# Clearing four attention operand tiles on GpSimd at an earlier point: after the last adapter matmul in place of after the last h tile

## The diff under test

GpSimd's `zero` waits for the last update matmul of the first phase (`up_mm` at its full count), the last reader of `b_hi` and `b_lo`, in place of the last `copy_predicated` of VectorE (`h_ready` at its full count). The four clears are the same, and so is all else.

```diff
             def zero():
-                pool.wait_ge(h_ready, ALL)
+                pool.wait_ge(up_mm, ALL)
                 for z in (kbd[0], kbd[1], vbd[0], vbd[1]):
                     pool.memset(z[:].bitcast(F32), 0.0).then_inc(zeroed, 1)
```

## What the kernel has to compute

```python
w = softmax(x @ router_W.T + router_b)                 # 8 experts
a_sum = einsum('bsh,arh->bsr', x, ctx as lora_A)       # rank 64
h = nan_to_num(x + 0.5 * sum_n w[n] * (a_sum @ lora_B[n].T), posinf=1e4, neginf=-1e4)
Q = h @ Wq.T + bq; K = ctx @ Wk.T + bk; V = ctx @ Wv.T + bv     # 32 heads of 32
attn = softmax(where(mask != 0, Q K^T / sqrt(32), -inf))
z = h + (attn V) @ Wo.T + bo
out = layernorm(z) * ln_g + ln_b
```

## Baseline

| | |
|---|---|
| three runs | 695.61 us median, 694.64 to 695.82 |
| profiled execution | 695.61 us, span 693.8 us |
| granted TensorE clock, mean | 0.993 |
| busy: PE, DVE, ACT, POOL | 666.1 us (96%), 493.6 (71%), 295.3 (43%), 208.5 (30%) |
| chain that ended last | PE 80%, DVE 8%, SPq 5%, DMA 3%, issue 2% |
| the four clears (L1122) | start at 345.6, 347.4, 349.1 and 350.9 us |

### Profiler output for the unedited kernel

How to read it: one execution, slowest core, us unless ns; L and a number is a source line. 1 busy time by engine, 2 the same in 40 slices (tenths; PEclk the granted TensorE clock), 3 DMA queues, 4 the chain that set the end, 5 groups by cost and what they waited for, 6 DMA issues and landing times.

```text
span 693.8 us, 10734 instructions
## 1 busy us (share of the span) xinstructions
PE 666.1 (96%) x3615; PEld 570.7 (82%) x3615; DVE 493.6 (71%) x948; ACT 295.3 (43%) x891; POOL 208.5 (30%) x215
## 2 busy tenths in 40 slices
PE   8999978999999999999998999999999999999995
PEld 6878757888798888888877888888888888888884
DVE  5679881557935775557826687888889888888734
ACT  4532321301322121401215675676666666666511
POOL 0210000200020000200043343565666566656652
PEclk9999998999999999999999999999999999999999
DMA  9975675223677239561446796353435244523311
GB/s 303 313 243 163 179 250 137 117 81 91 200 255 259 76 109 309 194 207 46 152 130 221 254 406 216 78 171 109 150 107 168 80 152 106 167 92 107 106 70 68
DMA packets 101062, 115.18 MB, mean 166 GB/s; under 512 B 41360, under 2 KB 75280, under 8 KB 101008
## 3 DMA queue, kind: packets, MB, share of 16 engines
q1 hardware_dynamic: 101008, 114.50, 51.1%
HBM read 68.33 MB, written 46.14 MB: 165 GB/s over the span
## 4 chain that ended last, share of the span: by engine, by line
PE 80%; DVE 8%; SPq 5%; DMA 3%; issue 2%; ACT 1%; POOL 0%; DVEq 0%; ACTq 0%
PE ps L539 24%; PE ps L541 23%; PE ps L540 23%; PE ps L681 4%; PE ps L590 3%; DMA qb<-q_cols 2%; PE ps L622 2%; SPq L451 2%; DVE w_lo L745 1%; SPq L444 1%; DMA stage<-WkT 1%; DVE q_sb L852 1%; PE ps L602 1%; SPq L346 1%; DMA stage<-BT 1%
## 5 line engine op out<-in xcount | busy, mean ns | idle before, releaser
L539 PE MATMUL ps<-act_hi,w_hi 128*128 128x512 f32 x256 | 103.0, 402 | 3.6 <-DVE q_sb L852 2.2
L539 PE MATMUL ps<-wo_hi,cx_hi 128*128 128x512 f32 x256 | 104.5, 408 | 0.0
L1053 ACT ACTIVATE s_sb<-s_sb,s_min 128x64 f32<-128x64 f32 x256 | 86.2, 338 | 42.4 <-DVE s_min L878 42.4
L1116 POOL TENSOR_TENSOR u_sb<-a_sb,w_sb 128x512 f32<-128x512 f32 x16 | 21.9, 1393 | 263.0 <-DVE w_sb L796 257.7
L540 PE MATMUL ps<-act_lo,w_hi 128*128 128x512 f32 x256 | 100.8, 394 | 0.0
L541 PE MATMUL ps<-act_hi,w_lo 128*128 128x512 f32 x256 | 100.7, 394 | 0.0
L541 PE MATMUL ps<-wo_hi,cx_lo 128*128 128x512 f32 x256 | 100.2, 392 | 0.0
L540 PE MATMUL ps<-wo_lo,cx_hi 128*128 128x512 f32 x256 | 100.2, 391 | 0.0
L1025 ACT ACTIVATE act_hi<-h_t 128x512 fp32r<-128x512 f32 x32 | 20.2, 633 | 160.2 <-DVE h_t L842 160.2
L1134 POOL TENSOR_TENSOR s_sb<-s_sb,s_min 128x256 f32<-128x256 f32 x64 | 39.4, 616 | 137.7 <-DVE s_min L878 137.7
L873 DVE SCALAR_TENSOR_TENSOR s_sb<-ps,mask_f 128x512 f32<-128x512 f32 x64 | 44.2, 691 | 51.3 <-PE ps L541 49.5
(11 more groups left out here) (110 smaller groups left out, 1513.9 us busy)
## 6 DMA issues: line engine op xcount, KB each, us to landing
q_cols<-q_sb SPq DMA_DIRECT2D x32, 512.0 KB, 4.5
qb<-q_cols SPq DMA_DIRECT2D x64, 256.0 KB, 3.5
x_sb<-xT SPq DMA_DIRECT2D x32, 256.0 KB, 3.1
h_rows<-hn_sb SPq DMA_DIRECT2D x32, 256.0 KB, 3.1
output_weights<-wo_sb SPq DMA_DIRECT2D x32, 256.0 KB, 2.7
z_sb<-h_rows SPq DMA_DIRECT2D x16, 512.0 KB, 4.3
out<-z_sb SPq DMA_DIRECT2D x15, 512.0 KB, 2.9
stage<-WkT SPq DMA_DIRECT2D x8, 512.0 KB, 6.3
```

Of the source, the lines that this page charges most:

```text
L539: pe.matmul(dst, lh, rh, start=(first and j == 0), stop=False)
L1053: act.activation(s_sb[c % 4][:, h, :], s_sb[c % 4][:, h, :], ACT.Exp, bias=s_min[c % 2][:, h:h + 1], scale=-1.0, accum_out=s_sum[c % 2][:, ...
L1116: pool.tensor_tensor(u_sb[t % 2][:], a_sb[:, t, :].unsqueeze(1).to_broadcast([P, NR, R]), w_sb[:, t, :].unsqueeze(2).to_broadcast([P, NR, ...
```

## Timing with the edit

Change in run time: +0.87%.

The changed kernel takes 701.13 us (median of five runs, 699.31 to 701.17) and the kernel before 694.64 us in the same five rounds: a ratio of 1.0087, 95% interval 1.0063 to 1.0109, which is 6.0 us slower (4.4 to 7.6). Of the executions behind this document two, one of the kernel before (978 us) and one of the first experiment (965 us), ran at a mean granted clock near 0.65, and the ratios leave them out. The profiled execution took 699.19 us with a span of 697.4, against 693.8 before.

The account below looks back on a forecast made before the run. It took SyncE's queue (h-row store, query loads, first key load) as the path: 5.0 us of tile delay, 0.9 absorbed, about 4.1 left, 695.6 + 4.1 = 699.7. It predicted 699.5 us, 8 in 10 between 695.3 and 700.4.

Parts of the forecast that it names:

- Clears that end earlier gain 0: SyncE's first key load, at 351.24, waits for a clear ending near 349.2; ending clears earlier was claimed to gain 0.
- Tensor_scalars and clears take turns; the tile comes 5.0 us later: Last h tile: the first tensor_scalar waits about 1.4 us for a clear, the other two 1.8 each; tile 5.0 later.
- TensorE turns the tile 0.9 us after it is ready, so 4.1 us reach the path: Turning of the last h tile at 346.43: 0.9 us of slack taken off the delay, about 4.1 us left.
- the sum: Whole kernel: the 4.1 us that reach the path added to the starting time, 695.6 + 4.1 = 699.7 us.
- About 4.1 us reach the path, and nothing gives them back: After the late h tile: TensorE and the loads both shift, so the whole 4.1 us stay in the time.
- the forecast of 4.1: Whole kernel: the predicted loss of about 4.1 us from the late last h tile.
- the 695.6 that the sum started from: Whole kernel: the time in us to which the prediction added its 4.1 us, giving 699.7.

Follow-up runs that it names:

- the first experiment: The change with the last h tile's three tensor_scalars written as scalar_tensor_tensor with a broadcast column, clears as early: 695.38 us, ratio 1.0006 to the kernel before.

## Afterwards

### Why the prediction was wrong: direction and mechanism held, the size did not

**The main cause.** The change puts four GpSimd clears of 1.81 us beside three short VectorE `tensor_scalar` operations, and the two kinds shut each other out for a whole instruction. They take 1.67, 2.11 and 2.10 us in place of 0.43, 0.42 and 0.42; the last h tile comes 4.6 us later, and TensorE stands still for 4.3 us before it turns that tile into rows. The copy of the last rows, their store, four query loads and the key loads follow one another behind that turning, so the first scores come 4.4 us later too. With these three operations alone written in a form of 0.69 us, and the clears as early as in the change, the kernel took 695.38 us, 1.0006 (0.9989 to 1.0023) of the kernel before. With the clears started right behind the three operations it took 694.57 us, 1.0005 (0.9989 to 1.002). With a 4.4 us reduce on VectorE in place of the collision it took 699.56 us, 1.0078 (1.005 to 1.0107), against 1.0087 and, measured again, 1.0081 for the change.

One profile of each kernel, in us from the start of the last update matmul:

| | turning of the last h tile | first scores | end of the span |
|---|---|---|---|
| before | 6.2 | 16.4 | 353.5 |
| the change, two profiles | 10.6, 10.6 | 20.9, 20.9 | 358.6, 358.5 |
| the change, three operations in the slower form | 6.9 | 17.1 | 357.7 |
| clears behind the three operations | 6.2 | 16.4 | 353.6 |
| the change, clears cut in half | 9.0 | 19.8 | 356.7 |
| before, with a reduce on VectorE | 10.3 | 20.6 | 359.1 |
| the change, idle matmuls in TensorE's wait | 10.6 | 20.9 | 357.5 |

**"Clears that end earlier gain 0."** Right. With the clears started behind the three operations, 1.6 us before their old place, no operation was stretched and the time was 1.0005 (0.9989 to 1.002) of before. The key loads stand behind the store of the last h rows and four query loads, and these go no earlier: the first key load went 10.97 us after the last update matmul had started, against 10.98 before.

**"Tensor_scalars and clears take turns; the tile comes 5.0 us later."** Right in mechanism, and 0.4 us too much in size: 1.24 + 1.69 + 1.68 = 4.6 us by the stretched durations. The evidence for it beforehand was of another kind: a subtract of two SBUF tiles beside a GpSimd multiply, which reads SBUF, took 1.53 us. A clear reads nothing, and a sum of two tiles beside one took its usual 0.69. That a clear would nevertheless take turns with `tensor_scalar` was a guess, and the runs bore it out. That it is a matter of turns, and not of the whole series of clears, is shown by clears cut in half: the same start and bytes, and the second and third operation took 1.25 us in place of 2.1, with the kernel at 697.49 us, 2.8 us above before.

The Trainium skill, "SBUF — State Buffer", section "Who interferes with whom", says that `tensor_scalar` can enter a mode with two ports, in which it and GpSimd shut each other out for a whole instruction, and that a VectorE instruction with two SBUF inputs does not contend with a GpSimd one that only writes. This case agrees with both: 0.42 became 2.11 us beside a clear, while the sum of two tiles took 0.69 beside one, as ever.

**"TensorE turns the tile 0.9 us after it is ready, so 4.1 us reach the path."** This term failed: the slack was 0.2 us, not 0.9, as a second look at the rows would have shown. The turning waits for two things: the tile itself, and the copy of the rows turned before it, which frees the PSUM bank. VectorE does that copy directly behind `select` of the last tile: in the kernel before it ended at 345.44 + 0.68 = 346.12, and TensorE went on at 346.43. So the slack was 0.3 us, 0.2 of it usable. In the change the copy is pushed back with the tile, and TensorE's wait is put down to it. With the tile 0.8 us late (the slower form) TensorE waited 0.6 us, which gives the same 0.2. Of the delay of 4.6 us, 4.4 reach TensorE: 349.42 - 338.81 = 10.61 us after the last update matmul started, against 346.43 - 340.26 = 6.17. The 0.4 too much in the delay hid part of this error, so that the two together made the sum only 0.3 too small; that it came so near is luck.

**"About 4.1 us reach the path, and nothing gives them back."** This step failed too, and it weighs more: the sum put nothing for what TensorE's clock does after the wait. There were two effects. After the 4.3 us of standing still the granted clock was 0.50 (1.2 GHz) for 3.3 us; matmuls went 0.43 us apart in place of 0.23, about eight of them, so 1.6 us. This did not make the first scores later: the kernel before stands 1.43 us before its first scores, waiting for the keys, and the change does not, so the slow stretch fills a wait that is there anyway. With TensorE kept busy through its wait by idle matmuls the clock stayed at 1.00, the 1.42 us before the scores came back, the first scores came as late as in the change, and the time was 1.0074 (1.0054 to 1.0094) of before, the same as the change within the intervals. The second slow stretch, at 373 to 377 us (granted clock 0.60), does add in the profile of the change: from TensorE's start at 373.28 to the scores at 377.71 it took 4.43 us, against 3.52 before (370.33 to 373.85), 0.9 us. The sum by the profile is then 4.4 + 0.9, less 0.3 recovered later: 5.0 us, which the spans give too (697.4 - 338.81 against 693.8 - 340.26). The second profile of the change gives 4.9, and the one with the idle matmuls, which has no slow stretch, 4.0. So by the profiles the wait is worth 4.0 us and the low clock behind it about 1.0, of which the sum had none. The comparison in the same rounds says 6.0 us (4.4 to 7.6) and, repeated, 5.6 (4.2 to 7.0). It is these differences that stand against the forecast of 4.1; the 695.6 that the sum started from was 694.64 in those rounds.

**What stays open.** The second slow stretch stands in both profiles of the change (0.60 and 0.65 over 373 to 377) and in that with the reduce (0.66), the three in which TensorE stood still for 4 us or more, and not in those with half clears or with idle matmuls. Just before it TensorE had stood for 1.89 us, but it did so in the kernel before as well, where the clock stayed at 1.00. Why it comes wasn't settled. With the slower form of the three operations the clock also fell (0.57 over 373 to 377), there behind a wait of 2.19 us for a query load; that profile took 4.1 us longer than the kernel before from the last update matmul on, while the median time was the same within its interval, and whether the early clears have a part in it isn't shown. The rest between 5.0 and 5.6 or 6.0 us lies within the intervals. The timed executions of the change had a mean granted clock of 0.984 to 0.988, the profiled one 0.988, so some of them may have spent more time at the low clock than the profile shows; no trace of them is there to tell.

### What to carry to other kernels

Before an idle engine's work is moved earlier, list what the other engines do in the new window. A GpSimd operation beside short VectorE operations in their fast form cost each of these about the rest of one GpSimd operation here (once, with short clears, nearly two), and it did so even for a clear that reads nothing. A start behind the three operations was free, and by the median time so was a slower form of them. And slack is counted to every wait of the consumer: look at what ended last, and also at the condition that comes just behind it on the same engine.

### What the runs showed that was not expected

- The taking of turns has an exception: with clears of 0.95 us the first tensor_scalar, issued at 342.61 during one half clear, let that and the next pass and took 1.75 us; the second and third let one pass.
- A stretch at half clock need not delay what comes behind it: the 1.6 us that TensorE lost in 3.3 us at 0.50 went into a wait for keys that was there anyway, 1.4 us long in the kernel before. The second such stretch did cost 0.9 us.
- The cost of a stall was the same, within the intervals, whether GpSimd or VectorE's own work makes it: 1.0081 with the collision, 1.0078 with a reduce of 4.42 us.
